# Two cross attentions: zero rows by DMA instead of by GpSimd, mask parts and output bias later on VectorE

**Profile.** How to read it: one execution, slowest core, us unless ns; L and a number is a source line. 1 busy time by engine, 2 the same in 40 slices (tenths; PEclk the granted TensorE clock), 3 DMA queues, 4 the chain that set the end, 5 groups by cost and what they waited for, 6 DMA issues and landing times. The chain is left out here.

```text
span 1516.5 us, 24529 instructions
## 1 busy us (share of the span) xinstructions
PE 1180.2 (78%) x8062; PEld 910.5 (60%) x8066; DVE 790.1 (52%) x2640; ACT 611.9 (40%) x1407; POOL 352.4 (23%) x442
## 2 busy tenths in 40 slices
PE   3763489999999599999635858243888669999998
PEld 3551256666666499999632525231444358998997
DVE  3556547777777631111485853595777484112111
ACT  1334545555554244443133533011555633444342
POOL 1210026666667500000150016370000040000000
PEclk9885679999999799999876979655999969999999
DMA  4250000000000000000353200017111000000000
GB/s 137 60 191 0 17 12 1 1 2 2 1 1 2 1 1 1 0 0 0 138 153 134 89 2 0 29 34 224 27 53 48 2 0 1 1 0 0 0 0 28
DMA packets 48669, 52.77 MB, mean 35 GB/s; under 512 B 6532, under 2 KB 43416, under 8 KB 47201
## 3 DMA queue, kind: packets, MB, share of 16 engines
q1 hardware_dynamic: 48592, 51.83, 10.7%
HBM read 37.69 MB, written 14.91 MB: 35 GB/s over the span
## 5 line engine op out<-in xcount | busy, mean ns | idle before, releaser
L1121 DVE SCALAR_TENSOR_TENSOR x_stream<-bank,e_gate_now,x_stream 128x128 f32 x288 | 81.1, 345 | 357.1 <-PE bank L1167 337.8
L1149 ACT ACTIVATE e_h<-bank,w_L_b 128x512 f32<-128x512 f32 x160 | 106.4, 689 | 152.2 <-PE bank L1199 152.2
L1652 ACT ACTIVATE L_prob<-bank 128x512 f32<-128x512 f32 x192 | 112.6, 602 | 116.7 <-PE bank L1692 115.2
L1167 PE MATMUL bank<-w_L_W,e_h 128*128 128x128 f32 x1280 | 155.3, 280 | 4.8 <-DVE x_stream L1121 2.8
L1167 PEld LDWEIGHTS bank<-w_L_W,e_h 128*128 128x128 f32 x1280 | 152.1, 195 | 9.5 <-DVE x_stream L1121 3.2
L1621 DVE TENSOR_REDUCE L_nmax<-bank 128x2 f32<-128x512 f32 x192 | 123.1, 684 | 26.1 <-PE bank L1682 24.8
L1682 PE MATMUL bank<-L_ks,L_qs 128*128 128x256 bf16 x384 | 81.6, 299 | 53.1 <-DMA L_ks<-L_stack 43.7
L1149 ACT ACTIVATE e_h<-bank 128x512 f32<-128x512 f32 x128 | 76.4, 599 | 113.8 <-PE bank L1199 107.7
L1197 PE MATMUL bank<-e_x_high,e_first_high 128*128 x288 | 119.5, 415 | 1.0 <-DVEq L1098 1.0
L1167 PEld LDWEIGHTS bank<-down_w,e_h 128*128 128x128 f32 x1024 | 118.6, 192 | 2.2
L880 ACT ACTIVATE ca_prob<-ca_sm,ca_mx 128x128 f32<-128x128 f32 (+1 forms) x256 | 112.9, 446 | 15.3 <-DVE ca_mx L837 15.3
(11 more groups left out here) (338 smaller groups left out, 2169.9 us busy)
## 6 DMA issues: line engine op xcount, KB each, us to landing
L_stack<-L_parts SPq DMA_DIRECT2D x48, 256.0 KB, 3.0
w_L_W<-in_L_W SPq DMA_DIRECT2D x2, 2560.0 KB, 11.5
L_qs<-L_stack SPq DMA_DIRECT2D x8, 432.0 KB
L_ks<-L_stack SPq DMA_DIRECT2D x8, 432.0 KB
L_qs<-L_stack SPq DMA_DIRECT2D x8, 396.0 KB
L_ks<-L_stack SPq DMA_DIRECT2D x8, 396.0 KB
up_w<-in_L_up_w SPq DMA_DIRECT2D x1, 2048.0 KB, 9.3
down_w<-in_L_down_w SPq DMA_DIRECT2D x1, 2048.0 KB, 13.8
```

The costliest lines, as they stand in the source:

```text
L1121: ins = nc.vector.scalar_tensor_tensor(xt, k.bank[DOWNS[e % ND]][:, t * P:(t + 1) * P], gate_now[:, t, e:e + 1], xt, ALU.mult, ALU.add)
L1149: nc.scalar.activation(h[e % 2][:, c, :], k.bank[UPS[u % NU]][:], act_fn, bias=w["L3_b1"][:, u:u + 1] if bias else 0.0).then_inc(act_r, 1)
L1167: ins = nc.tensor.matmul(o, h[e % 2][:, c, t * P:(t + 1) * P], second[:, e, c * P:(c + 1) * P], start=(c == 0), stop=(c == 3 and not gated))
L1652: nc.scalar.activation(flat(prob[h % NP][:]), k.bank[BE[h % 2]][:], ACT.Exp, scale=SCALE).then_inc(ex_r, 1)
```

**Old kernel.**

| | before |
|---|---|
| median of three runs | 1517.56 us |
| profiled execution, its own time | 1518.38 us |
| span in the trace | 1516.5 us |
| PE busy | 1180.2 us (78%) |
| DVE busy | 790.1 us (52%) |
| POOL busy | 352.4 us (23%) |
| share of 16 DMA engines, queue q1 | 10.7% |
| L2: start of first block, first load, first matmul of second block | 775.4, 801.8, 806.9 us |
| L3: start of first block, first load, first matmul of second block | 991.8, 1043.1, 1051.1 us |

**Reference program.**

```python
def _L3_xattn_ref(q, k, v, kv_mask, Wq, bq, Wk, bk, Wv, bv, Wo, bo):
    N_HEADS, HEAD_DIM = 16, 8
    B, Qlen, _ = q.shape
    qh = (q @ Wq.T + bq).reshape(B, Qlen, N_HEADS, HEAD_DIM).transpose(0, 2, 1, 3)
    kh = (k @ Wk.T + bk).reshape(B, Klen, N_HEADS, HEAD_DIM).transpose(0, 2, 1, 3)
    vh = (v @ Wv.T + bv).reshape(B, Klen, N_HEADS, HEAD_DIM).transpose(0, 2, 1, 3)
    score = jnp.einsum('bhqd,bhkd->bhqk', qh, kh) / np.sqrt(HEAD_DIM)
    score = jnp.where(kv_mask[:, None, None, :], score, jnp.float32(-10000.0))
    attn = jax.nn.softmax(score, axis=-1)
    out = jnp.einsum('bhqk,bhkd->bhqd', attn, vh)
    out = out.transpose(0, 2, 1, 3).reshape(B, Qlen, D_MODEL)
    return out @ Wo.T + bo
```

**Change tried.** The six clears of GpSimd in each cross attention go away. In their place SyncE issues, as the first thing of the block, six DMAs that write the rows from ROWS to 127 of each ring tile from one zero row in DRAM, read again for each row: 29 rows of 4 KB in L2 and 74 rows of 8 KB in L3. The loads no longer wait for a clear; TensorE waits for the zero rows at the start of the second block. On VectorE the mask parts of L3 come after the first turn of four batches, and the output bias after both turns; the loop over the two turns is written out.

```diff
--- before.py
+++ after.py
@@ -1432,7 +1432,6 @@
     ROWS = R + (6 if masked else 3)
     SLOTS = (0, 0, 0, 1, 1, 2), (0, 1, 2, 0, 1, 0)
     LATE = 1 if H > 8 else 0
-    PAD = 96 if ROWS > 96 else 0
     SCALE = float(D) ** -0.5
     stack = nc.dram_tensor(f"{tag}_stack", [B, 2, ROWS * HL], BF16).ap()
     maxima = nc.dram_tensor(f"{tag}_maxima", [B, 2, 6 * HB * P], BF16).ap()
@@ -1449,7 +1448,7 @@
         sem = lambda n: k.sem(f"{tag}_" + n)
         each = lambda n, c: [sem(f"{n}{j}") for j in range(c)]
 
-        stacked, rows_clear = each("stacked", RING), sem("rows_cleared")
+        stacked, rows_clear, zeroed = each("stacked", RING), sem("rows_cleared"), sem("zeroed")
 
         def load(sp, b):
 
@@ -1472,6 +1471,8 @@
             with nc.Block() as block:
                 @block.sync
                 def _(sp):
+                    for x in qs + ks:
+                        sp.dma_start(x[ROWS:P, :], k.d["stack_fill"][0:1, 0, 0:HL].to_broadcast([P - ROWS, HL])).then_inc(zeroed, 16)
                     sp.dma_start(stack[:, 0, R * HL:ROWS * HL].rearrange("b (r c) -> b r c", c=HL), k.d["stack_fill"][0:1, 0:ROWS - R, 0:HL].to_broadcast([B, ROWS - R, HL])).then_inc(fill, 16)
                     sp.dma_start(stack[:, 1, R * HL:(R + 3) * HL].rearrange("b (r c) -> b r c", c=HL), k.d["stack_fill"][1:2, 0:3, 0:HL].to_broadcast([B, 3, HL])).then_inc(fill, 16)
                     if masked:
@@ -1491,17 +1492,14 @@
                             sp.dma_start(stack[:, 1, (R + 3 + j) * HL:(R + 4 + j) * HL].rearrange("b (h t) -> b h t", h=H), mpart[:, j, :].unsqueeze(1).to_broadcast([B, H, L])).then_inc(fill, 16)
                     sp.wait_ge(fill, 16 * (6 if masked else 2))
                     sp.wait_ge(wrote, B // S * 16 * 12)
-                    sp.wait_ge(rows_clear, 1)
                     for b in range(RING):
                         load(sp, b)
 
                 @block.gpsimd
                 def _(pool):
-                    for x in qs + ks:
-                        ins = nc.gpsimd.memset(x[PAD:P, :], 0.0)
-                    ins.then_inc(rows_clear, 1)
                     for n, x in enumerate(val):
-                        pool.wait_ge(rows_clear, n + 1)
+                        if n >= 1:
+                            pool.wait_ge(rows_clear, n)
                         nc.gpsimd.memset(x[:, :, :, 0:1], 1.0)
                         nc.gpsimd.memset(x[:, :, :, 1:32], 0.0).then_inc(rows_clear, 1)
 
@@ -1521,17 +1519,8 @@
                     v.sem_inc(v_r, S)
                     if masked:
                         order.mark(cp(mask[:], w["mask_bytes"][:]))
-                        v.wait_ge(fill, 48)
-                        order.mark(cp(mfloat[:], mrow[:]))
                         order.settle()
-                        order.mark(ts(mfloat[:], mfloat[:], -1.0, 1.0, ALU.mult, ALU.add))
-                        order.settle()
-                        for j, c in enumerate(bf16_parts(-1e4 * np.sqrt(np.float32(D)))):
-                            ins = ts(mpart[:, j, :], mfloat[:], c, None, ALU.mult)
-                        ins.then_inc(const_r, 1)
-                    order.close()
-                    tt(stream[:], stream[:], w[f"{tag}_bo"][:].unsqueeze(1).to_broadcast([P, NT, P]), ALU.add)
-                    with v.Fori(0, B // S) as i:
+                    for i in range(B // S):
                         for s in range(S):
                             v.wait_ge(qk_ps, i * S + s + 1)
                             ts(qk[s][:, 0:L], k.bank[s][:, 0:L], w[f"{tag}_bq"][:, 0:1], None, ALU.add)
@@ -1550,6 +1539,17 @@
                         for s in range(S):
                             v.wait_ge(part_r[1], i * S + s + 1)
                             tt(part(i * S + s, 2), rest[s][:], part(i * S + s, 1), ALU.subtract).then_inc(part_r[2], 1)
+                        if masked and i == 0:
+                            v.wait_ge(fill, 48)
+                            order.mark(cp(mfloat[:], mrow[:]))
+                            order.settle()
+                            order.mark(ts(mfloat[:], mfloat[:], -1.0, 1.0, ALU.mult, ALU.add))
+                            order.settle()
+                            for j, c in enumerate(bf16_parts(-1e4 * np.sqrt(np.float32(D)))):
+                                ins = ts(mpart[:, j, :], mfloat[:], c, None, ALU.mult)
+                            ins.then_inc(const_r, 1)
+                    tt(stream[:], stream[:], w[f"{tag}_bo"][:].unsqueeze(1).to_broadcast([P, NT, P]), ALU.add)
+                    order.close()
 
                 @block.tensor
                 def _(pe):
@@ -1790,6 +1790,7 @@
 
             @block.tensor
             def _(pe):
+                pe.wait_ge(zeroed, 16 * 2 * RING)
                 tensor_slot(pe, 0, 0, None, None)
                 tensor_slot(pe, 0, 1, 0, None)
                 with pe.Fori(0, TURNS) as i:
```

**Estimate beforehand.** The second block's wait for the stack to be written and loaded was taken to bound the change. L2's +20 us and L3's +42 to +75 us gave +62 to +95 us; taking +80 gave 1598 us, range 1563 to 1626.

**Effect.** Run time went up by 4.2%.

The changed kernel takes 1580.91 us, the median of four runs (1579.15 to 1581.44), beside 1518.0 us for the kernel before in the same comparison. The medians are 62.9 us apart. The comparison puts the ratio at 1.0423, with a 95% interval of 1.0409 to 1.0437; the quotient of the two medians, 1.0414, lies inside it.

The account below looks back on a forecast made before the run.

Parts of the forecast that it names:

- The number of engines is the largest divisor of the row count up to 16: Zero row DMAs in both cross attentions: 29 rows (L2) would use one DMA engine, 74 rows (L3) two.
- L2: 27 us of zero rows on one engine, the stack writes behind them, first load 20 us later: L2, before the second block: 6 x 29 rows at 26 GB/s delay the stack loads from 801.8 to about 822 us.
- L3: zero rows take 70 to 103 us, first load 42 to 75 us later: L3, before the second block: 222 rows on each of two engines move the loads from 1043.1 to 1085 to 1118 us.
- The mask row's load queues behind the zero rows, VectorE's second turn waits for it, and about 22 us follow: L3, after the zero rows: some 22 us of VectorE's turn, stack writes and mask rows come before the loads.
- VectorE's gain is swallowed: L3's first turn could begin about 22 us sooner without the clears, but the later loads would cancel that.
- The way to the other side: Zero rows spread over 16 engines, some 11 us; L3 loads 17 us sooner, L2 loses 2: 1503 us; chance of faster 0.11.

**Why the prediction was right, and which of its terms was too large.**

The main cause: a DMA of 29 zero rows (in L2, the first of the two cross attentions) ran on one of the 16 DMA engines and a DMA of 74 zero rows (in L3, the second) on two, and the stack writes, on which the loads of the second block wait, stood behind them. The share of engines was 6.4% and 12.5% while the zero rows moved. With nothing changed but the cut of each DMA (29 rows as 16 and 13, 74 rows as 64 and 10), the kernel took 1510.56 us instead of 1580.91 us, and the kernel before took 1515.82 us beside it.

1. *The number of engines is the largest divisor of the row count up to 16.* Right. It was inferred from loads of 99 and 54 rows, which kept 70.3% and 55.9% of the engines busy, 11 and 9 of 16. The Trainium skill ("DMA: Bandwidth & Descriptors", "Why a DMA increments its semaphore by 16 and not by 1") states this rule, and the trace agrees with 6.4% and 12.5% for 29 and 74 rows.

2. *L2: 27 us of zero rows on one engine, the stack writes behind them, first load 20 us later.* Right: 26 GB/s on that engine, the last zero rows at some 803 us, 29 us after the start, and the first load 21.4 us later. (The prediction puts the 24 writes of 0.7 us at 18 us; their product is 17 us, which changes the sum by 1 us.)

3. *L3: zero rows take 70 to 103 us, first load 42 to 75 us later.* The cause is right, the size too large. The zero rows took 70 us and the first load came 42.1 us later, both at the low end. The upper figure took its rate from loads of 8 KB rows on nine engines, 17.7 GB/s each. The zero rows, also of 8 KB, ran at 53 GB/s on two engines, 26.5 GB/s each; at that rate 3.64 MB take 69 us. With the low end of this term the prediction's own sum is +62 us, beside 62.9 us measured, so this term alone accounts for the forecast of 1598 us (+80 us) where 1580.91 us was measured, still inside the range of 1563 to 1626 us.

4. *The mask row's load queues behind the zero rows, VectorE's second turn waits for it, and about 22 us follow.* The size is right and the path is not. The wait was there, 62.16 us, and bound nothing: with the mask row loaded first, VectorE was through some 62 us sooner, and L3's first load came 93.2 us after the start of the block instead of 93.5 us. What follows the zero rows is the stack writes' own time in the DMA queue. SyncE could not issue them before 1062 us, as its issues of the DMAs ahead of them took 10.7 to 11.9 us each, and 21 of the 24 only after 1083 us, when the zero rows were through. The first load came 23 us after that. That this is near the 22 us of the prediction, which counted VectorE's turn in, is luck.

5. *VectorE's gain is swallowed.* Right. The gain is real: with the clears back on GpSimd and the new order kept, the kernel took 1505.25 us beside 1515.82 us before, 10.6 us less. In the changed kernel the first turn of four batches also began 22.6 us earlier, and the DMA queue gave it all back.

6. *The way to the other side: zero rows on all engines, L3's loads 17 us sooner, 1503 us.* It did not happen in the changed kernel. The version with each DMA cut in two shows what it would have been worth: 7.6 us in L3 and 1510.56 us in all. There the 8 KB rows ran at 203 GB/s with 98.2% of the engines busy, and not at the 330 GB/s to which the estimate (3.6 MB in 11 us) comes. The clears on GpSimd with the new order on VectorE were faster still, 1505.25 us.

The account closes. L2's first load came 21.4 us later and L3's 42.1 us later, 63.5 us in all, and 62.9 us were measured. For the cut version the same sum is +1.7 and -7.6, or -5.9 us, with 5.3 us measured; for the clears on GpSimd with the new order it is -0.6 and -9.6, or -10.2 us, with 10.6 us measured.

**What to carry to other kernels.**

Before clearing or filling a part of a tile by DMA, look at its number of rows: 29 rows ran on one engine and 74 on two, and cutting them into 16 + 13 and 64 + 10 turned a loss of 62.9 us into a gain of 5.3 us here. The price is not only that DMA's own time, but that of the DMAs issued behind it in the same queue: SyncE needed 21.0 us to issue the first three stack writes behind L3's zero rows, and a write took up to 22.0 us from issue to landing, against 3.2 us for the median, although 14 of the 16 engines had no zero rows to move. Whether issuing the zero rows behind the writes would have avoided the loss as well was not tried. And when a change has two parts, time each alone: here one gained 10.6 us and the other lost far more than that.

**What the runs showed of the hardware.**

- The rate of one DMA engine on 8 KB rows into SBUF depended on how many engines moved them: 26.5 GB/s on two, 17.7 GB/s on nine (loads from the stack, another source), and 12.7 GB/s with nearly all 16 busy (zero rows cut in two, 203 GB/s at 98.2%). 4 KB rows came at 26 GB/s each, on one engine and on eleven. What limits the 8 KB rows to some 160 to 200 GB/s in all was not tried.
- SyncE's issues ran only a few DMAs ahead. In L3 the first three zero row DMAs were issued in 2.0 us; while these were still moving, each further issue took 10.7 to 11.9 us, about the time of one such DMA (606 KB at 53 GB/s are 11.4 us). So up to 1060 us the DMAs that would have used the 14 idle engines were not issued.
- GpSimd's clears held VectorE up in L3, but only some of its operations. The three mask part operations took 10.75 us beside the clears and 0.69 us without them, and the cast of the mask 4.46 us against 1.93 us; the bias additions that read PSUM (`L_qk<-bank`) took 0.47 or 0.48 us either way. The Trainium skill ("SBUF — State Buffer", "SBUF: two separate sides") says that the port pair that VectorE and GpSimd share is an exclusive lock held for a whole instruction; the trace agrees, as the single mask operation (`L_mfloat<-L_mfloat`) took 3.56 us beside the clears, the length of one clear (10.69 us for three). It ended at 1005.94 us and the next one at 1009.53 us, each some 0.14 us after a clear (1005.80 and 1009.40 us).
